# Attention batches of 18 steps, with the last three steps of one run inside the first three of the next

**Trace summary.** How to read it: one execution, slowest core, us unless ns; L and a number is a source line. 1 busy time by engine, 2 the same in 40 slices (tenths; PEclk the granted TensorE clock), 3 DMA queues, 4 the chain that set the end, 5 groups by cost and what they waited for, 6 DMA issues and landing times. The chain is left out here.

```text
span 2212.8 us, 31114 instructions
## 1 busy us (share of the span) xinstructions
PE 1963.3 (89%) x13120; PEld 1025.0 (46%) x13120; DVE 921.1 (42%) x1948; ACT 806.6 (36%) x1457; POOL 162.4 (7%) x157
## 2 busy tenths in 40 slices
PE   0499999999999969999959999999999998799997
PEld 0244444444444435655534444444444453465554
DVE  5446436435534524443432632542461452433432
ACT  2135426425534623222312542552453263322221
POOL 1300000000000002100040000010010000210100
PEclk9989999999999989999979999999999999899999
DMA  3200000000000033100000000000000000510000
GB/s 103 83 1 2 1 1 1 1 1 1 1 1 1 1 82 111 58 1 1 1 29 1 1 1 1 1 1 1 1 1 1 1 2 9 150 54 1 20 20 19
DMA packets 48794, 42.36 MB, mean 19 GB/s; under 512 B 16944, under 2 KB 37424, under 8 KB 48304
## 3 DMA queue, kind: packets, MB, share of 16 engines
q1 hardware_dynamic: 40720, 35.47, 5.4%
q10 hardware_dynamic: 7936, 4.91, 1.0%
HBM read 35.31 MB, written 5.06 MB: 18 GB/s over the span
## 5 line engine op out<-in xcount | busy, mean ns | idle before, releaser
L885 DVE TENSOR_REDUCE qp<-banks 128x1 f32<-128x512 f32 (+3 forms) x1024 | 441.4, 484 | 351.1 <-PE banks L613 350.6
L771 ACT ACTIVATE probs<-banks 128x512 f32<-128x512 f32 (+1 forms) x768 | 362.1, 523 | 288.8 <-PE banks L621 288.7
L613 PE MATMUL banks<-k_t,q 31*128 31x512 f32 (+3 forms) x2048 | 402.0, 489 | 6.2 <-ACT k_t L750 6.2
L621 PE MATMUL banks<-q,k_t 32*128 32x512 f32 (+3 forms) x2048 | 384.5, 470 | 0.0
L1180 PE MATMUL banks<-fx_hi,gu 128*128 128x512 f16 (+1 forms) x704 | 268.5, 381 | 2.9 <-ACT hid L1260 2.9
L1180 PE MATMUL banks<-fx_lo,gu 128*128 128x512 f16 (+1 forms) x704 | 266.8, 379 | 0.0
L613 PEld LDWEIGHTS banks<-k_t,q 31*128 31x128 f32 x2048 | 174.5, 191 | 97.1 <-issue 44.2
L589 PE MATMUL banks<-tri,ident_b 128*128 128x128 bf16 (+1 forms) x768 | 182.8, 251 | 22.1 <-DVE qp L885 21.6
L589 PEld LDWEIGHTS banks<-tri,ident_b 128*128 128x128 bf16 x768 | 71.9, 97 | 259.1 <-issue 123.3
L597 PE MATMUL banks<-tri_t,ident_b 128*128 128x128 bf16 (+1 forms) x768 | 178.5, 239 | 0.3 <-ACT probs L771 0.3
L621 PEld LDWEIGHTS banks<-q,k_t 32*128 32x128 f32 x2048 | 167.8, 184 | 16.3 <-issue 7.6
(11 more groups left out here) (158 smaller groups left out, 2173.0 us busy)
## 6 DMA issues: line engine op xcount, KB each, us to landing
w_room<-in_gate_q_t SPq DMA_DIRECT2D x20, 256.0 KB, 3.0
w_room<-in_up_q_t SPq DMA_DIRECT2D x20, 256.0 KB, 3.5
w_room<-in_down_q_t SPq DMA_DIRECT2D x20, 256.0 KB, 4.0
out<-x SPq DMA_DIRECT2D x4, 1024.0 KB, 4.3
x<-in_Wqkv_t SPq DMA_DIRECT2D x4, 768.0 KB, 7.2
x<-in_x SPq DMA_DIRECT2D x1, 3072.0 KB, 11.5
w_room<-gate_up_b_parts ACTq DMA_DIRECT2D x8, 352.0 KB, 9.0
x<-in_x SPq DMA_DIRECT2D x1, 1024.0 KB, 12.1
```

The lines of the kernel that those rows point to most:

```text
L613: t = pe.matmul(dst[:, o:o + w], q1[r:r + ROWS_S, n % 2, i * P:(i + 1) * P], k_t[r:r + ROWS_S, n % 3, 0:w], start=False, stop=last, skip_g ...
L621: t = pe.matmul(dst[:, o:o + w], k_t[r:r + ROWS_T, n % 3, j * P:(j + 1) * P], q2[r:r + ROWS_T, n % 2, S - w:S], start=False, stop=last, sk ...
L771: act.activation(probs[:, (b * PAIRS + p) % 3, h, o:o + w], room(("T", b, head_unit(p, part, h)))[:, 0:w], ACT.Exp).then_inc(p_ready, 1)
L885: t = dve.tensor_reduce(qp[:, i, 2 * p + h, NEG_MAX:NEG_MAX + 1], src[:, o:o + w], AX.X, ALU.max, negate=True)
```

**Old kernel.**

| what | before |
|---|---|
| median of 3 runs | 2212.52 us (2210.65 to 2213.21) |
| the profiled execution: time, span | 2214.58 us, 2212.8 us |
| TensorE matmuls busy (PE) | 1963.3 us, 89% of the span |
| VectorE busy (DVE) | 921.1 us, 42% |
| ScalarE busy (ACT) | 806.6 us, 36% |
| GpSimd busy (POOL) | 162.4 us, 7% |
| mean granted TensorE clock | 0.96 of full speed |

**Reference program.**

```python
qkv = jnp.clip(jnp.einsum('bsd,ed->bse', hidden_states, Wqkv), -CLIP_QKV, CLIP_QKV)
q, k, v = jnp.split(qkv, [D_MODEL, 2 * D_MODEL], axis=-1)
q = _layer_norm(q, q_ln_w, q_ln_b)
k = _layer_norm(k, k_ln_w, k_ln_b)
...
scores = jnp.einsum('bqhd,bkhd->bhqk', q, k) * scale
scores = scores + slopes[None, :, None, None] * rel[None, None]
scores = jnp.where(causal[None, None], scores, jnp.float32(-1e+30))
probs = jax.nn.softmax(scores, axis=-1)
out = jnp.einsum('bhqk,bkhd->bqhd', probs, v).reshape(B, S, D_MODEL)
return jnp.einsum('bsd,ed->bse', out, Wout)
```

**Patch.** 18 steps a batch.

A batch now has 18 steps (0 to 17). What steps 18, 19 and 20 did is done in steps 0, 1 and 2 of the next batch, beside its own first scores; after the last batch three steps stand alone. V of the next batch is still projected in steps 0 and 1, but the V tile is still read until step 2: the projection is copied to a buffer by ScalarE (in attention b too, where VectorE read it straight from PSUM), and VectorE writes the V tile in step 3. The output projection moves to steps 3 and 4. The transposes of the next batch's first Q and K stand at the end of step 17. The lists that give out the banks follow the same order, and waits name the batch that a turned pair belongs to.

```diff
-            LAST_STEP = PAIRS + 4
+            STEPS = PAIRS + 2
+            TAIL = 3
...
+            ALL_STEPS = [(b, s) for b in range(B) for s in range(STEPS)] + [(B, s) for s in range(TAIL)]
+
+            def scored(b, s):
+                return s if b < B and s < PAIRS else None
+
+            def turning(b, s):
+                if s >= TAIL:
+                    return b, s - TAIL
+                return (b - 1, PAIRS - 1) if b >= 1 and s == 0 else None
+
+            def next_quad(b, s):
+                return s // 2 + 1 if b < B and s % 2 == 1 and s // 2 + 1 < QUADS else None
+
+            def maxed_quad(b, s):
+                return s // 2 - 1 if b < B and s % 2 == 0 and s >= 2 else None
+
+            def starting(b, s):
+                if s % 2 == 1 and s >= 5:
+                    return b, s // 2 - 2
+                return (b - 1, QUADS - 1) if b >= 1 and s == 1 else None
+
+            def ending(b, s):
+                if s % 2 == 0 and s >= 6:
+                    return b, s // 2 - 3
+                return (b - 1, QUADS - 2 + s // 2) if b >= 1 and s in (0, 2) else None
...
-            EVACS = 8 if is_b else 12
...
                     def step(b, s):
-                        n = s // 2
-                        p = s if s < PAIRS else None
-                        turned = s - 3 if 3 <= s < PAIRS + 3 else None
-                        projecting = s in (PAIRS, PAIRS + 1) and b + 1 < B
+                        p, turned = scored(b, s), turning(b, s)
+                        projecting = s >= PAIRS and b + 1 < B
                         if projecting:
                             project(b + 1, 2 * (s - PAIRS))
                         masks(b, p, 0, turned, 0)
-                        if s % 2 == 1 and n + 1 < QUADS:
-                            turn_q(b, n + 1)
-                        if s % 2 == 0 and 0 <= n - 3 < QUADS:
-                            values(b, n - 3, (1, 2, 3))
+                        if next_quad(b, s) is not None:
+                            turn_q(b, next_quad(b, s))
+                        if ending(b, s) is not None:
+                            values(*ending(b, s), (1, 2, 3))
                         masks(b, p, 0, turned, 1)
                         products(b, p, 0, turned)
                         if projecting:
                             project(b + 1, 2 * (s - PAIRS) + 1)
                         masks(b, p, 1, turned, 0)
-                        if s % 2 == 1 and n + 1 < QUADS:
-                            turn_k(b, n + 1)
-                        if s % 2 == 0 and 0 <= n - 1 < QUADS:
-                            turn_q_with_max(b, n - 1)
+                        if next_quad(b, s) is not None:
+                            turn_k(b, next_quad(b, s))
+                        if maxed_quad(b, s) is not None:
+                            turn_q_with_max(b, maxed_quad(b, s))
                         masks(b, p, 1, turned, 1)
                         products(b, p, 1, turned)
                         masks(b, p, 2, turned, 0)
-                        if s % 2 == 1 and 0 <= n - 2 < QUADS:
-                            values(b, n - 2, (0,))
-                        if s % 2 == 0 and 0 <= n - 3 < QUADS:
-                            turn_values(b, n - 3)
+                        if starting(b, s) is not None:
+                            values(*starting(b, s), (0,))
+                        if ending(b, s) is not None:
+                            turn_values(*ending(b, s))
                         masks(b, p, 2, turned, 1)
                         products(b, p, 2, turned)
                         if 12 <= s < 16 and b + 1 < B:
                             take_turn(("norm", b + 1, s - 12))
                             norm.turn(pe, b + 1, s - 12, TURN_BANK)
-                        if s in (0, 1):
+                        if s in (3, 4) and b >= 1:
+                            output(b - 1, s - 3)
+                        if s in (0, 1) and b < B:
                             project(b, 4 + s)
-                        if s in (2, 3) and b >= 1:
-                            output(b - 1, s - 2)
-                        if s == LAST_STEP and b + 1 < B:
+                        if s == STEPS - 1 and b + 1 < B:
                             turn_q(b + 1, 0)
                             turn_k(b + 1, 0)
...
-                            if is_b and g == 2:
-                                continue
-                            if is_b:
+                            if is_b and g < 2:
                                 if b >= 1:
                                     act.wait_ge((q2_turned, k_turned)[g], quad(b, 0))
                                 else:
...
                                                src.rearrange("p (h d) -> p h d", d=HD), ACT.Copy,
                                                scale=(c_q, c_qkv)[g]).then_inc(evac, 1)
                                 continue
-                            if u >= 4:
+                            if u >= 4 and not is_b:
                                 act.wait_ge(qk_ready, b * 8 + u - 3)
                             elif b >= 1:
-                                act.wait_ge(v_ready, (b - 1) * NT + u + 1)
+                                act.wait_ge(v_ready, (b - 1) * NT + u % 4 + 1)
...
+                            src = tmp[:, u % 4, :].rearrange("p (h d) -> p h d", d=HD)
+                            dve.wait_ge(evac, b * 12 + u + 1)
                             if is_b:
-                                dve.wait_ge(proj, b * 12 + u + 1)
-                                dve.scalar_tensor_tensor(
-                                    out=dst, in0=room(("project", b, u)).rearrange("p (h d) -> p h d", d=HD),
-                                    scalar=c_qkv, in1=biases.rearrange("p (h d) -> p h d", d=HD), op0=ALU.mult,
-                                    op1=ALU.add).then_inc(v_ready, 1)
+                                dve.tensor_tensor(dst, src, biases.rearrange("p (h d) -> p h d", d=HD), ALU.add)\
+                                    .then_inc(v_ready, 1)
                             else:
-                                dve.wait_ge(evac, b * 12 + u + 1)
-                                dve.tensor_scalar(dst, tmp[:, u % 4, :].rearrange("p (h d) -> p h d", d=HD), CLIP, -CLIP,
-                                                  ALU.min, ALU.max).then_inc(v_ready, 1)
+                                dve.tensor_scalar(dst, src, CLIP, -CLIP, ALU.min, ALU.max).then_inc(v_ready, 1)
...
+                            maxima(b, p, 2)
+                        if s == STEPS - 1 and b + 1 < B and not is_b:
                             normalise_qk(b + 1, 3)
...
-                        if s in (0, 1):
-                            finish_values(b, 4 + s)
-                        if s in (2, 3) and b >= 1:
-                            add_out(b - 1, s - 2)
+                        if s == 3 and b < B:
+                            finish_values(b, 4)
+                            finish_values(b, 5)
+                        if s in (3, 4) and b >= 1:
+                            add_out(b - 1, s - 3)
```

More of the change, by code:

```diff
@@ L435, in slot_uses @@
                 uses = [("project", 0, u) for u in range(8)]
[L436 to L445, removed]
-                        if s in (0, 1):
-                            uses += [("project", b, 8 + 2 * s + half) for half in range(2)]
-                        if s in (2, 3) and b >= 1:
-                            uses += [("out", b - 1, 2 * (s - 2) + half) for half in range(2)]
+                for b, s in ALL_STEPS:
+                    p, turned = scored(b, s), turning(b, s)
+                    for part in range(3):
+                        if s >= PAIRS and b + 1 < B and part < 2:
+                            uses += [("project", b + 1, 4 * (s - PAIRS) + 2 * part + half) for half in range(2)]
+                        for h in range(2):
+                            if p is not None:
+                                uses.append(("S", b, head_unit(p, part, h)))
+                            if turned is not None:
+                                uses.append(("T", turned[0], head_unit(turned[1], part, h)))
+                    if s in (0, 1) and b < B:
+                        uses += [("project", b, 8 + 2 * s + half) for half in range(2)]
+                    if s in (3, 4) and b >= 1:
+                        uses += [("out", b - 1, 2 * (s - 3) + half) for half in range(2)]
                 return uses + [("out", B - 1, i) for i in range(NT)]
@@ L453, in turn_uses @@
                 uses = [("q1", 0, 0), ("k", 0, 0)]
-                for b in range(B):
-                    for s in range(LAST_STEP + 1):
-                        n = s // 2
[L457 to L465, removed]
-                        if s in (2, 3) and b >= 1:
-                            uses += [("attn", b - 1, 2 * (s - 2)), ("attn", b - 1, 2 * (s - 2) + 1)]
-                        if s == LAST_STEP and b + 1 < B:
```

(85 more changed lines are left out.)

**Outcome.** Faster: a run takes 1.8% less time than it did.

The changed kernel takes 2172.41 us (median of 4 runs, 2169.18 to 2176.0) against 2211.59 us before: a ratio of 0.9823, with an interval of 0.9806 to 0.9841, or 39 us less. The execution in its trace took 2176.0 us.

The account below looks back on a forecast made before the run. The prediction took TensorE to set the pace where the change acts. About 28 us from the shorter drain plus some 8 us of clock, off 2211.59 us, led to 2176 us, 2152 to 2196 in 8 of 10 cases.

Parts of the forecast that it names:

- TensorE sets the pace at the boundary, and what is taken out there counts in full: Where the change acts, TensorE was said to set the pace, busy 89% of the span against VectorE's 42%.
- The drain gives 5.4 us per boundary in attention b and 3.8 in attention a, 28 us in all: Between batches: about 10.8 us of drain goes out, 5.4 returns in steps 0 to 2; attention a also waits for Q.
- In attention a TensorE waits 1.6 us for the normalised Q: First-stage boundaries: after GpSimd's power ends, two normalisations of about 0.5 us follow, so TensorE waits about 1.6 us.
- Pair 15's turned products are nearly free beside the new scores: Steps 0 to 2 of the next batch: score and turned products start together and overlap, as in a full step.
- Half clock costs 4 to 5 us per boundary: After the drain, score products and twelve projection products run below full clock; estimated loss 4 to 5 us per boundary.
- The two round trips stay, so only a third of this, 8 us, comes back: Two round trips between Q's transpose and the first scores remain, so only a third of the clock loss returns, some 8 us.
- Moving V's finish and the output products costs nothing: Moving V's finish and the output products by a step was said to move work that engines have room for.
- The strongest way to a slower time: TensorE stalls 6 us more per boundary than is gained, about 2218 us: Longer wait for normalised Q and fuller steps 3 and 4 stall TensorE, giving about 2218 us; slower had chance 0.03.

**Why the prediction was right, and which of its terms were not.**

The main cause of the 39 us: behind a batch boundary TensorE spends far less time at half its clock, and the drain between batches is shorter. Before, the clock was at half for 10.2 us behind each of the six boundaries; after, for 3.4 us at each of the three of attention a and for none right behind those of attention b. The proof for the clock is the kernel before, left as it was but with two waits of TensorE (between the transposes of Q and K, and before the first scores) filled with spare products: it took 2185.3 us in place of 2209.9, with a drain of the same length. Laid out by traces cut at the same products, and with the waits filled in both kernels so that the full clock is held, the six boundaries are 21.4 us shorter by the structure alone (2.7 us each in attention a, 4.4 in attention b), and 21.8 us of the 43.2 us gained at the boundaries is clock. Elsewhere 4.6 us is lost again. By whole times the clock's share is larger: with the waits filled the kernel before took 2184.3 us and the changed one 2170.4, 14 us apart, and 25 to 27 us came with the filling. So the halves hold for the boundaries, and for the whole only roughly.

- *TensorE sets the pace at the boundary, and what is taken out there counts in full.* Nearly right: 43.2 us at the boundaries became 38.6 us of the span. The time forecast, 2176 us, lay 4 us from the 2172.4 measured, but that is in part luck: the drain gave 6.6 us less than forecast, the clock 13.8 us more, and 4.6 us went elsewhere.
- *The drain gives 5.4 us per boundary in attention b and 3.8 in attention a, 28 us in all.* The mechanism was right and the size too big: 4.4 and 2.7, 21.4 in all. What went out before the first scores was a little more than forecast: in attention b the way from pair 15's to pair 0's first score product fell from 52.6 to 42.5 us, 10.1 us, since the value products also fill the round trip for K. What came back behind them was mis-sized: steps 0 to 4 take 57.1 us where they take 51.4 at full clock before, 5.7 us more and not 3.9 (5.4 less the 1.5 us of value products ahead of the first scores). Of this, 1.2 us is waits that the forecast had not: 0.44 and 0.17 us for VectorE's row maxima in step 0, and 0.62 us in step 3, where a transpose now waits for the bank that VectorE reads late. The other 4.5 us is the work itself; which products cost the 0.6 us more was not laid out.
- *In attention a TensorE waits 1.6 us for the normalised Q.* Right: after the change it waits 1.72 us there, and the stretch from pair 15 to pair 0 with its waits filled is 1.85 us longer than in attention b.
- *Pair 15's turned products are nearly free beside the new scores.* Right. With mask products put between the two kinds, so that they run one after the other, a boundary with undisturbed clock grew from 99.6 to 102.2 us. Issuing all of one kind before the other (2168.7 us) did not undo the overlap. The Trainium skill's page "TensorE: Matmul & The Clock Gate", section "Part 3: Packing small matmuls", says that products with few contracted rows run concurrently when they lie in different row groups. This trace agrees: four of them start within 0.02 us (1323.25 to 1323.27).
- *Half clock costs 4 to 5 us per boundary.* Right: filling the waits shortened steps 0 to 4 from 56.2 to 51.4 us, 4.8 us.
- *The two round trips stay, so only a third of this, 8 us, comes back.* This step failed: 21.8 us of about 28 came back at the boundaries. The round trips do carry most of the fall: with only these two filled in the kernel before, all six stretches went, while filling the three other waits left 2201.5 us. But the change does not leave both as they were. The one before the first scores is now filled by value products, and pair 15 runs beside those scores. In attention b the stretch is gone at all three boundaries (at the third the clock falls later, in step 3, for 3.4 us); in attention a, with its wait for the norm, 3.4 us of 10.2 are left, and filling the wait removed them there. The filled wait alone may not be enough: with mask products between the two kinds it stayed filled, and yet the clock fell in step 0 of three boundaries. How much each of the two does was not separated.
- *Moving V's finish and the output products costs nothing.* Nearly right. No wait for V's finish shows; the 0.62 us in step 3 is named above.
- *The strongest way to a slower time: TensorE stalls 6 us more per boundary than is gained, about 2218 us.* It did not come, and its sum does not come out: 6 us at six boundaries is 36 us, about 2248.
- *Not forecast:* what the batches take between pair 5 and pair 15, where nothing was changed. In attention a and b together three batches lost 1.4 to 1.5 us each (71.4 us against 69.9 in two of them, 72.7 against 71.3 in the third) and one gained 1.4 (69.9 against 71.3). The clock makes the difference, behind a pause for the next batch's norm. The same place in the second batch of attention a, first before the change, where the clock held, then after, where it fell:

```profile
390.68 0.66 PE L566 MATMUL banks<-ident,qp 128*128 128x128 f32 x4 [1.30 <-DVE x_lo L343]
...
391.38 0.69 PE L613 MATMUL banks<-k_t,q 31*128 31x512 f32 x1
```

```profile
383.92 1.08 PE L587 MATMUL banks<-ident,qp 128*128 128x128 f32 x4 [1.30 <-DVE x_lo L343]
...
385.14 1.21 PE L637 MATMUL banks<-k_t,q 31*128 31x512 f32 x1
```

The pause of 1.3 us is the same in both kernels. The fall comes and goes with the run: with waits filled in the kernel before, the third batch of attention a took 69.9 us and no longer 71.3, though nothing in it had changed. So these 2.9 us are no sure price of the change; why the clock falls behind this pause in one batch and not in another stays open.

**What to carry to other kernels.**

A pipeline's drain between two batches can cost more than its work and its waits: here short pauses right before dense work left that work at half clock, and this was at least half of the prize. So read the granted clock of the stretch behind a drain before pricing a change to it, and fill the last waits before the dense work, with real work of the other batch if there is some. What is put back beside full steps must be priced with its new waits on other engines, not by its products alone.

**What the runs showed of the hardware.**

The clock fell to half behind each boundary although no pause of TensorE in the 15 us before the fall was longer than 0.87 us. Mostly the last two of five pauses (0.87 and 0.85 us in attention a) decided it: twelve products of 256 columns, put into those two, saved 4.8 us of a step 0 of 13.95 us, while filling only the other three left the fall at all six boundaries, shorter at four of them. The Trainium skill's page "TensorE: Matmul & The Clock Gate", section "What's actually happening", says that the array's clock is at half speed by default and that activity releases it. The 0.63 of step 0 before and the 1.00 with filled waits agree.

It is not pauses alone, though. With masks between the two kinds of products in step 0, nothing was added before step 0, and yet the clock fell in three boundaries, 3.2 to 3.4 us after step 0 had begun. TensorE was busy 19.58 of 20.00 us of such a step 0. Ahead of the fall stood score and turned products that each read 31 or 32 of the 128 rows, now one kind after the other, with short mask products and one pause of 0.42 us. What of the activity it is that counts, and whether the transposes between the pauses count in full, these runs do not tell apart.
